# Rounds taken in pairs, a ring of weights and paced gathers in a field-interaction tower

**Profile.** How to read it: one execution, slowest core, us unless ns; L and a number is a source line. 1 busy time by engine, 2 the same in 40 slices (tenths; PEclk the granted TensorE clock), 3 DMA queues, 4 the chain that set the end, 5 groups by cost and what they waited for, 6 DMA issues and landing times.

```text
span 986.6 us, 10125 instructions
## 1 busy us (share of the span) xinstructions
PE 799.9 (81%) x3792; PEld 288.6 (29%) x3792; DVE 594.7 (60%) x512; ACT 196.1 (20%) x333; POOL 589.2 (60%) x612
## 2 busy tenths in 40 slices
PE   0403276888788899999888899999888899999969
PEld 0101122232223333333233333333333333333313
DVE  0000345756767766668677666678686565787940
ACT  1201122122022221321122212230222213210001
POOL 6777367455758766677768576677787566210110
PEclk9956579989999999999999999999999899999979
DMA  9411035576949836697779366679697365875970
GB/s 326 141 26 27 13 65 108 123 148 124 183 90 191 165 76 125 122 180 156 146 144 192 75 139 128 123 141 190 123 192 146 68 129 114 167 148 118 185 157 0
DMA packets 33272, 128.61 MB, mean 130 GB/s; under 512 B 10500, under 2 KB 11268, under 8 KB 20168
## 3 DMA queue, kind: packets, MB, share of 16 engines
q0 software_dynamic: 30208, 117.48, 59.3%
q1 hardware_dynamic: 3016, 10.50, 2.9%
HBM read 27.26 MB, written 0.01 MB: 28 GB/s over the span
## 4 chain that ended last, share of the span: by engine, by line
PE 47%; POOL 18%; DMA 11%; issue 10%; another core or an unknown queue 9%; DVE 3%; ACT 1%; DVEq 0%; POOLq 0%
PE main_ps L313 25%; POOL emb L228 15%; DMA prod<-prod 11%; PE z_ps L337 10%; PE x_ps L368 7%; DVE prod L401 3%; POOL prod L240 3%; PE x_ps L293 2%; PE main_ps L368 2%; PE main_ps L314 1%; ACT quad_t L435 1%; ACT e_t L424 0%; DMA idx<-in_ids 0%; DMA emb<-in_tbl,idx 0%
## 5 line engine op out<-in xcount | busy, mean ns | idle before, releaser
L401 DVE TENSOR_TENSOR prod<-main_ps,quad_t 128x1024 f32<-128x1024 f32 x448 | 523.9, 1217 | 234.3 <-PE main_ps L314 171.3
L228 POOL DMA_INDIRECT emb<-in_tbl,idx x512 | 495.6, 968 | 190.2 <-issue 150.4
L313 PE MATMUL main_ps<-e_t,w_sb 64*128 64x512 f32 x1024 | 507.5, 633 | 88.5 <-issue 44.5
L314 PE MATMUL main_ps<-e_t,w_sb 64*128 64x512 f32 x1024 | 507.5, 633 | 0.0
L313 PEld LDWEIGHTS main_ps<-e_t,w_sb 64*128 64x128 f32 x1024 | 187.2, 195 | 361.0 <-issue 233.2
L337 PE MATMUL z_ps<-prod,const_sb 128*32 128x512 f32 x1280 | 170.5, 623 | 63.5 <-DMA prod<-prod 61.9
L240 POOL DMA_DIRECT2D prod<-prod x96 | 93.4, 973 | 170.4 <-DVE prod L401 167.3
L314 PEld LDWEIGHTS main_ps<-e_t,w_sb 64*128 64x128 f32 x1024 | 187.2, 195 | 0.0
L401 DVE TENSOR_TENSOR prod<-main_ps,e_t 128x1024 f32<-128x1024 f32 x64 | 78.0, 1218 | 119.6 <-PE main_ps L314 48.2
L424 ACT ACTIVATE e_t<-x_ps 128x512 f32<-128x512 f32 x64 | 38.3, 598 | 557.3 <-PE x_ps L293 416.2
L435 ACT ACTIVATE quad_t<-x_ps 32x512 f32<-32x512 f32 x224 | 131.4, 586 | 2.7
(11 more groups left out here) (11 smaller groups left out, 25.0 us busy)
## 6 DMA issues: line engine op xcount, KB each, us to landing
prod<-prod POOLq DMA_DIRECT2D x96, 1024.0 KB
emb<-in_tbl,idx POOLq DMA_INDIRECT x512
w_sb<-in_w SPq DMA_DIRECT2D x5, 1280.0 KB
w_sb<-in_w SPq DMA_DIRECT2D x1, 1024.0 KB
z_sb<-in_ctx SPq DMA_DIRECT2D x64, 2.0 KB
w_sb<-in_w SPq DMA_DIRECT2D x1, 512.0 KB
w_sb<-in_w SPq DMA_DIRECT2D x1, 448.0 KB
w_sb<-in_w SPq DMA_DIRECT2D x1, 384.0 KB
```

The lines of the kernel that those rows point to most:

```text
L228: pool.indirect_dma_start(out=emb[:, n % G_SLOTS, s, odd * EMBED:(odd + 1) * EMBED], out_offset=None, in_=tables[f], in_offset=bass.Indire ...
L313: nc.tensor.matmul(main_ps[:, slot, :], w_sb[LOW, u, :], even[LOW, 0, :], start=True, stop=True)
L314: nc.tensor.matmul(main_ps[:, slot + 1, :], w_sb[UP, u, :], odd[UP, 0, :], start=True, stop=True)\
L401: nc.vector.tensor_tensor(prod[:, s:s + 2, :], main_ps[:, slot:slot + 2, :], e_q, ALU.mult)\
```

**Timings so far.**

| what | value |
|---|---|
| median of 3 runs | 987.6 us (983.28 to 991.99) |
| the profiled execution | 988.42 us, span 986.6 us |
| PE (matmul) busy | 799.9 us, 81% |
| DVE busy | 594.7 us, 60% |
| ACT busy | 196.1 us, 20% |
| POOL busy | 589.2 us, 60% |
| chain that ended last | PE 47%, POOL 18%, DMA 11%, issue 10%, unknown releaser 9% |
| one gather on POOL | 0.94 us, with 0.30 us before the next |
| PE from one unit's start to the next, at full clock | 0.86 us |
| starts of DVE's second to fourth product | 47.13, 58.33 and 69.53 us |
| DMA share of 600 to 900 us, by hundreds | 0.77, 0.71, 0.67 |
| moved by DMA | 128.61 MB, of it read from HBM 27.26 MB |

**Computes.**

```python
e = stack([tbl_f[ids[:, f]] for f in range(32)], axis=1)      # 2048 x 32 x 64, tables of 1000 to 125000 rows
p, q = e[:, ids_x, :], e[:, ids_y, :]                         # the 496 pairs of fields i < j
z = einsum('bpj,bpj->bp', einsum('bpi,pij->bpj', p, w), q)    # one 64 x 64 matrix for each pair: 2048 x 496
h = concatenate([z, dense_ctx], axis=1)                       # 2048 x 512
h = maximum(h @ W_top1 + b_top1, 0.0)                         # 512 wide
h = maximum(h @ W_top2 + b_top2, 0.0)                         # 256 wide
y = h @ W_top3
```

**Patch.** TensorE now does eight units in a row (two rounds) and then the sums of the two rounds in front of them. The products have 16 slots instead of 12. The weights lie in a ring of 64 units, loaded in parts of eight, four times over, instead of all 128 units once. A gather of duo n waits until duo n - 2 is transposed for n below 10, n - 3 below 16, and n - 6 after that. In rounds without a fold GpSimd also waits for the round's products once pacing has begun. The transfers of the context and the output follow the list of events, and the last layer has a buffer of its own.

```diff
--- before.py
+++ after.py
@@ -17,6 +17,11 @@
 GATHERS = 16 * 2 * SUBS
 
 
+def ahead(n):
+
+    return 2 if n < 10 else 3 if n < DUOS else G_SLOTS
+
+
 def pair_index(i, j):
     return i * (FIELDS - 1) - i * (i - 1) // 2 + j - i - 1
 
@@ -61,12 +66,11 @@
 FIRST_OF_QUAD = [min((u for u, (k, _, q) in enumerate(UNITS) if k == "low" and q == Q), default=-1) for Q in range(QUADS)]
 FINAL_OF_QUAD = [max((u for u, (k, _, q) in enumerate(UNITS) if k == "high" and q == Q), default=-1) for Q in range(QUADS)]
 ROUNDS_KT = ROUNDS // KTILES
-W_PARTS = [(a, min(a + 16, NUNIT)) for a in (0, 1, 3, 6, 10, 15, 21)] + [(a, a + 20) for a in (28, 48, 68, 88, 108)]
-W_PARTS = [(a, b) for (a, _), (b, _) in zip(W_PARTS, W_PARTS[1:] + [(NUNIT, 0)])]
+W_SLOTS, W_PART = 64, 8
+W_PARTS = W_SLOTS // W_PART
 MAIN = 3
-P_SLOTS = 12
-PAST = 2
-LAG = 4
+P_SLOTS = 16
+TURN = 2
 E_SLOTS = 8
 Q_SLOTS = 8
 G_SLOTS = 6
@@ -124,13 +128,14 @@
         for u in range(NUNIT):
             ev += due.get(t * NUNIT + u, [])
             ev.append(("unit", t, u))
-            if u % ROUND == LAG - 1:
-                r = t * ROUNDS + u // ROUND - PAST
-                if r >= 0:
-                    ev.append(("reduce", r // ROUNDS, r % ROUNDS))
-                    if r % ROUNDS_KT == ROUNDS_KT - 1:
-                        ev.append(("z", r // ROUNDS, r % ROUNDS // ROUNDS_KT))
-    ev += [("reduce", TILES - 1, ROUNDS - k) for k in range(PAST, 0, -1)] + [("z", TILES - 1, KTILES - 1)]
+            if u % (TURN * ROUND) == TURN * ROUND - 1:
+
+                for r in range(t * ROUNDS + u // ROUND + 1 - 2 * TURN, t * ROUNDS + u // ROUND + 1 - TURN):
+                    if r >= 0:
+                        ev.append(("reduce", r // ROUNDS, r % ROUNDS))
+                        if r % ROUNDS_KT == ROUNDS_KT - 1:
+                            ev.append(("z", r // ROUNDS, r % ROUNDS // ROUNDS_KT))
+    ev += [("reduce", TILES - 1, ROUNDS - k) for k in range(TURN, 0, -1)] + [("z", TILES - 1, KTILES - 1)]
     return ev + [("mlp", TILES - 1, n) for n in range(MLP_STEPS)]
 
 
@@ -161,13 +166,12 @@
         emb = sb("emb", [P, G_SLOTS, SUBS, P])
         e_t = sb("e_t", [P, E_SLOTS, TILE])
         quad_t = sb("quad_t", [P, Q_SLOTS, 2, TILE])
-        w_sb = sb("w_sb", [P, NUNIT, P])
+        w_sb = sb("w_sb", [P, W_SLOTS, P])
         prod = sb("prod", [P, 2 * P_SLOTS, TILE])
+        y_sb = sb("y_sb", [1, TILE])
         z_sb = sb("z_sb", [P, KTILES, TILE])
         h1 = sb("h1", [P, HID1 // P, TILE])
         h2 = sb("h2", [P, HID2 // P, TILE])
-
-        y_sb = h1[0:1, 0, :]
         w1_sb = sb("w1_sb", [P, KTILES, HID1])
         w2_sb = sb("w2_sb", [P, HID1 // P, HID2])
         w3_sb = sb("w3_sb", [P, HID2 // P])
@@ -182,7 +186,7 @@
         mlp_in = sem("mlp_in")
         ctx_in = sem("ctx_in")
         idx_in = [sem("idx_first"), sem("idx_rest")]
-        w_in = [sem(f"w_in{k}") for k in range(len(W_PARTS))]
+        w_in = [sem(f"w_in{k}") for k in range(W_PARTS)]
         gathered = [sem(f"gathered{s}") for s in range(G_SLOTS)]
         transposed = sem("transposed")
         kept = sem("kept")
@@ -190,7 +194,7 @@
         mains = sem("mains")
         products = sem("products")
         folded = sem("folded")
-        dma_folded = [sem(f"dma_folded{k}") for k in range(3)]
+        dma_folded = [sem(f"dma_folded{k}") for k in range(4)]
         reduced = sem("reduced")
         z_out = sem("z_out")
         mlp_ps = sem("mlp_ps")
@@ -220,8 +224,9 @@
                 if n == DUOS and k == 0:
                     pool.wait_ge(idx_in[1], 16)
                     pool.nop(nofuse=True)
-                if n >= G_SLOTS and k == 0:
-                    pool.wait_ge(transposed, n - G_SLOTS + 1)
+                if n >= ahead(n) and k == 0:
+
+                    pool.wait_ge(transposed, n - ahead(n) + 1)
                     pool.nop(nofuse=True)
                 odd, s = divmod(k, SUBS)
                 f = 2 * m + odd
@@ -238,19 +243,24 @@
                 pool.wait_ge(products, NUNIT * t + ROUND * (r + 1))
                 pool.nop(nofuse=True)
                 pool.dma_start(prod[:, s:s + 4, :].rearrange("p a n -> p (a n)"), prod[:, s + 4:s + 8, :].rearrange("p a n -> p (a n)"),
-                               accum_op=ALU.add).then_inc(dma_folded[n % 3], 16)
+                               accum_op=ALU.add).then_inc(dma_folded[n % 4], 16)
 
             todo = [(n, k) for n in range(TILES * DUOS) for k in range(2 * SUBS)]
-            seen = G_SLOTS
+            seen = 0
             for kind, t, n in EVENTS:
                 if kind == "duo":
-                    seen = duo_number(t, n) + 1 + G_SLOTS
+                    seen = duo_number(t, n) + 1
                 elif kind == "unit" and n % ROUND == ROUND - 1:
-                    room = len([g for g in todo if g[0] < seen])
-                    for _ in range(min(room, POOL_GATHERS if t or n > 10 * ROUND else room)):
+                    paced = t > 0 or n > 10 * ROUND
+                    room = len([g for g in todo if g[0] < seen + ahead(g[0])])
+                    for _ in range(min(room, POOL_GATHERS) if paced else room):
                         gather(*todo.pop(0))
                     if n // ROUND in DMA_FOLDS:
                         fold(t, n // ROUND)
+                    elif paced:
+
+                        pool.wait_ge(products, NUNIT * t + n + 1)
+                        pool.nop(nofuse=True)
             for s in range(G_SLOTS):
                 pool.wait_ge(gathered[s], GATHERS * (TILES * DUOS // G_SLOTS))
 
@@ -258,26 +268,32 @@
         def _(sp):
             sp.dma_start(idx[:, 0, :], ids[:, 0, :]).then_inc(idx_in[0], 16)
             sp.dma_start(const_sb[:, :], const).then_inc(const_in, 16)
-            for k, (a, b) in enumerate(W_PARTS):
-                sp.dma_start(w_sb[:, a:b, :], wsrc[:, a:b, :]).then_inc(w_in[k], 16)
-                if k == 6:
-                    sp.dma_start(idx[:, 1:, :], ids[:, 1:, :]).then_inc(idx_in[1], 16)
+            def load_weights(n):
+
+                if n >= W_PARTS:
+                    sp.wait_ge(mains, W_PART * (n - W_PARTS + 1))
+                a, s = W_PART * n % NUNIT, W_PART * (n % W_PARTS)
+                sp.dma_start(w_sb[:, s:s + W_PART, :], wsrc[:, a:a + W_PART, :]).then_inc(w_in[n % W_PARTS], 16)
+
+            for n in range(W_PARTS):
+                load_weights(n)
+            sp.dma_start(idx[:, 1:, :], ids[:, 1:, :]).then_inc(idx_in[1], 16)
             for dst, src in ((w1_sb, w1), (w2_sb, w2)):
                 sp.dma_start(dst[:, :, :], src).then_inc(mlp_in, 16)
             for dst, src in ((w3_sb, w3), (b1_sb, b1), (b2_sb, b2)):
                 sp.dma_start(dst[:, :], src).then_inc(mlp_in, 16)
-            for t in range(TILES):
-                for kt in range(KTILES):
-                    if CTX_ROWS[kt]:
-
-                        sp.wait_ge(z_out, KTILES * t + kt + 1)
-                    for row, f in CTX_ROWS[kt]:
-                        sp.dma_start(z_sb[row:row + 1, kt, :], ctx_t[f:f + 1, t * TILE:(t + 1) * TILE]).then_inc(ctx_in, 16)
-                if t > 0:
-                    sp.wait_ge(evicted, EVICTED["mlp", t - 1, MLP_STEPS - 1])
-                    sp.dma_start(out[:, (t - 1) * TILE:t * TILE], y_sb).then_inc(y_out, 16)
-            sp.wait_ge(evicted, EVICTED["mlp", TILES - 1, MLP_STEPS - 1])
-            sp.dma_start(out[:, (TILES - 1) * TILE:], y_sb).then_inc(y_out, 16)
+            for kind, t, n in EVENTS:
+                if kind == "unit" and n % W_PART == W_PART - 1 and NUNIT * t + n + W_SLOTS < NUNIT * TILES:
+                    load_weights((NUNIT * t + n) // W_PART + W_PARTS)
+                elif kind == "z":
+                    if CTX_ROWS[n]:
+
+                        sp.wait_ge(z_out, KTILES * t + n + 1)
+                    for row, f in CTX_ROWS[n]:
+                        sp.dma_start(z_sb[row:row + 1, n, :], ctx_t[f:f + 1, t * TILE:(t + 1) * TILE]).then_inc(ctx_in, 16)
+                elif kind == "mlp" and n == MLP_STEPS - 1:
+                    sp.wait_ge(evicted, EVICTED["mlp", t, n])
+                    sp.dma_start(out[:, t * TILE:(t + 1) * TILE], y_sb[:, :]).then_inc(y_out, 16)
             sp.wait_ge(y_out, 16 * TILES)
 
         @block.tensor
@@ -301,17 +317,17 @@
                             pe.wait_ge(kept, (DUOS - 2) * t + DUOS - d)
                         else:
                             pe.wait_ge(evicted, EVICTED["duo", t, d])
-                for k, (a, _) in enumerate(W_PARTS):
-                    if t == 0 and u == a:
-                        pe.wait_ge(w_in[k], 16)
+                if u % W_PART == 0:
+                    n = (NUNIT * t + u) // W_PART
+                    pe.wait_ge(w_in[n % W_PARTS], 16 * (n // W_PARTS + 1))
                 done = NUNIT * t + u - MAIN + 1
                 if done > 0:
 
                     pe.wait_ge(products, done)
                 slot = 2 * ((NUNIT * t + u) % MAIN)
```

(13 more changed lines are left out.)

**Outcome.** New time over old: 0.9815, so faster.

The kernel after takes 964.23 us (959.9 to 970.67, 10 runs) against 986.01 us for the one before. The ratio is 0.9815, with a 95% interval of 0.9769 to 0.986. The profiled execution took 963.89 us, with a span of 962.1 us. Some executions of a kernel run in a slower state, so every ratio and interval here compares the others alone, and a ratio can differ from that of the two medians.

The account below looks back on a forecast made before the run. Once the kernel runs steadily, TensorE was taken to set the pace, with the first 125 us held up by late wake-ups. The sum was 987.6 - 30 - 12 + 6 + 5 = 957; predicted 955 us, range 915 to 992.

Parts of the forecast that it names:

- the unknown waits at the start: First 125 us: chain waits of 40.37 and 32.18 us without known releaser, read as late wake-ups while GpSimd gathers far ahead.
- The start: First 125 us, TensorE nearly idle: holding GpSimd's gathers to two duos ahead was to bring back 30 of 72.5 us.
- The ring: Weights' queue: reading the weights four times moves 25 MB more beside the folds, counted as 5 us lost.
- The credit for fewer fold waits: TensorE's 61.9 us of fold waits: more slack before sums and half the matmul switches, counted as 12 us gained.
- eight units in a row run into VectorE: Pairs of rounds: units take 0.86 us on TensorE, 1.155 on VectorE; up to 1 us per pair, counted as 6 in all.
- The rival that was named: Every tile: held-back GpSimd falls behind with gathers and folds, TensorE waits more, 1,010 us; slower by over 1% given 0.15.

**Why the time fell by 22 us, and why the parts were sized wrongly.**

**The main cause is the pacing of the gathers.** With the pacing alone put into the old kernel it took 952.21 us against 987.06, ratio 0.9602 (0.955 to 0.9654). With everything but the pacing it took 985.38 us, ratio 0.9983 (0.9935 to 1.0031). By the count of products, 28.4 us of the pacing's gain are there at the end of the first tile (304.6 instead of 333.0 us).

**The mechanism was read rightly in the main.** The prediction took the unknown waits at the start for wake-ups that come late while GpSimd gathers without a pause. In the old kernel GpSimd issued 80 gathers back to back, from 3.62 to 103.53 us, and ScalarE started on the fourth duo 35.7 us after TensorE had begun to transpose it at 45.05. Held to two duos ahead in the new kernel, that time was 14.7 us. Held to one, with 3.3 us or more of pause after every eight gathers, it was 1.2 us, hardly more than the transposition itself, and no unknown wait was left in the first 100 us. Less weight traffic at the start was no cure: with the ring of weights alone ScalarE took that duo at 73.00 us instead of 80.73, and the kernel's time did not change (ratio 1.0017, 0.9975 to 1.0059).

What was late can be told more closely: every late start is that of an engine that waits for TensorE. These rows are from the old kernel's timelines of VectorE and, where ACT stands, of ScalarE.

```profile
47.13 1.22 DVE L401 TENSOR_TENSOR prod<-main_ps,quad_t 128x1024 f32<-128x1024 f32 x1 [13.27 <-remote]
58.33 1.23 DVE L401 TENSOR_TENSOR prod<-main_ps,e_t 128x1024 f32<-128x1024 f32 x1 [9.97 <-remote]
69.53 1.23 DVE L401 TENSOR_TENSOR prod<-main_ps,quad_t 128x1024 f32<-128x1024 f32 x1 [9.98 <-remote]
80.73 0.60 ACT L424 ACTIVATE e_t<-x_ps 128x512 f32<-128x512 f32 x1 [40.39 <-remote]
91.93 1.23 DVE L401 TENSOR_TENSOR prod<-main_ps,e_t 128x1024 f32<-128x1024 f32 x1 [21.17 <-remote]
103.14 1.23 DVE L401 TENSOR_TENSOR prod<-main_ps,quad_t 128x1024 f32<-128x1024 f32 x1 [9.98 <-remote]
```

The six starts lie 11.2 us apart, which is the time of about nine gathers of 1.25 us, and stand in the order in which TensorE did the work they wait for: the second, third and fourth unit, done by 42.8 us, the fourth transposition, done by 45.8, then the fifth and sixth unit. So TensorE's completions were handed on one after the other, one in 11.2 us. With the ring of weights alone they are again 11.2 us apart, in the same order, from 50.6 to 106.6 us. What TensorE itself waited for came on time: its fifth unit began at 81.38, as ScalarE's copy ended at 81.33.

GpSimd was hit as well, by its own wait for a transposition. In the old kernel's timeline of GpSimd:

```profile
102.59 0.94 POOL L228 DMA_INDIRECT emb<-in_tbl,idx  x1 [0.30 <-issue]
116.54 0.95 POOL L228 DMA_INDIRECT emb<-in_tbl,idx  x1 [13.01 <-remote]
```

GpSimd stopped at 103.53 for the fifth transposition, which TensorE had begun at 95.22 for 1.11 us. It went on only at 116.54, so the delay outlives the gathering: by 13.0 us after 80 gathers in a row, and by 6.9 us after 40 in the new kernel. That looks like a backlog that grows with the number of gathers; what it consists of was not found. The loading of instructions is not it: the trace has one packet on each of the two instruction queues in the first 125 us. The Trainium skill, SBUF — State Buffer, section Who interferes with whom, knows one contention between engines, that of VectorE and GpSimd for a shared pair of ports. That cannot be the whole of it here, since ScalarE, which that section gives ports of its own, was 35 us late. Whether the number of gathers outstanding or the unbroken issue matters was not told apart: holding them to one duo ahead changes both.

**The start was credited 5 us too little.** The prediction credited 30 us to the pacing. Pacing alone gained 35 us by the medians, 28 in the first tile. The rest of that gain, about 7 us, lies behind it, in these two traces nearly all in the fourth tile (195.9 us instead of 201.8). The wait for products in rounds without a fold was never tried by itself, so its share is open.

**The ring cost nearly twice what was counted.** The prediction counted 5 us for 25 MB more. Put on top of the pacing, the ring took the old kernel from 952.21 to 962.11 us, measured in two series of executions; within one series, ring and 16 slots together took it from 952.21 to 960.65. That is 8 to 10 us. The transfer engines' share in 300 to 500 us rose from 0.69 to 0.78, and TensorE's waits before its sums rose from 76.7 to 93.7 us. The likely reason is that single folds landed later, though the mean load left room; when each fold landed was not measured, so this is a reading and not shown. The Trainium skill, DMA: Bandwidth & Descriptors, section Issuing engines are not separate DMA queues, says that transfers issued by ScalarE, SyncE or GpSimd run on the same 16 transfer engines and interleave; these numbers agree with it.

**The credit for fewer fold waits was not earned.** The prediction counted 12 us. The line of fold waits did fall, from 61.9 to 45.5 us, but that is not time gained. With all of the change except the pairs of rounds the kernel took 960.65 us; with the pairs, 964.23. By the traces the pairs removed 42 us of waits before the sums and brought 27 us of waits before the main products and 20 us of busy time. Some of the 42 us is a single wait of 15.7 us in the first tile, for a fold that GpSimd issued behind 16 gathers. Pauses also cost clock: eight selector matmuls took 1.87 us after a wait of 2.10 us, 1.07 us without. The ratios against the old kernel are 0.9704 (0.9656 to 0.9753) without the pairs and 0.9815 (0.9769 to 0.986) with them, from different series. So the pairs gained nothing, and cost 0.4% by the medians and 1% by the ratios.

**That eight units in a row run into VectorE was seen rightly and priced at half.** The prediction counted 6 us, because the transposition in the middle of most pairs lets VectorE catch up. In the new kernel's timeline of TensorE the eighth unit of a run, at 672.04, starts late:

```profile
671.40 0.59 PE L329 MATMUL main_ps<-e_t,w_sb 64*128 64x512 f32 x1
672.04 0.69 PE L329 MATMUL main_ps<-e_t,w_sb 64*128 64x512 f32 x1
673.10 2.78 PE L353 MATMUL z_ps<-prod,const_sb 128*32 128x512 f32 x24
```

Two starts lie 0.64 us apart where 0.43 is the rule, 0.2 us for the pair. Over 64 pairs that would be 13 us, an estimate from this one pair. The waits that the trace puts down to VectorE before main products give the same size: 8.3 us with single rounds, 20.3 with pairs, 12 us more.

So the forecast of 955 us was near the measured 964 in part by luck. Its sum gave 30 us to the pacing and 1 us of gain to all the rest together (12 for the folds, less 6 for VectorE and 5 for the ring). Measured were 35 us of gain from the pacing and 12 us of loss from the rest. The two errors, 5 and 13 us, have opposite signs, and most of what is left of them is the difference between the sum of 957 and the measured time.

The rival that was named, GpSimd falling behind with gathers and folds when it is held back, did not decide the time: in the first 150 us GpSimd issued 108 instructions instead of 109. It came about once, though. With the pacing alone TensorE stood for 16.9 us, up to 135.57 us, before a fold that GpSimd had issued 18 us after its products were done, behind 16 gathers. In the old kernel no wait for a fold was longer than 6.9 us. A fold put ahead of such a run of gathers was not tried.

**What to carry to other kernels.**

A wait in the chain without a known releaser, while one engine issues small transfers in an unbroken run, is a reason to pause that engine, even if nothing in the program makes the others wait for it. Put the late starts of all engines in one list: if they are evenly spaced and stand in the order of one producer's work, it is that producer's completions that are late, and not the engines that start. Run ahead by as little as the consumer needs: two duos (952 us) beat six (987), and one (962) was no better than two. Do not let a transfer that others wait for queue behind a run of gathers. Test each part of a bundled change alone, for here one part gained 35 us and the others took back 12. A wait that shrinks in the list is a gain only if the waits of the same engine before its other work, and its busy time, do not rise.

**What the runs showed of the hardware.**

While GpSimd issued gathers at 1.25 us each for 100 us, the starts that wait for TensorE came 11.2 us apart and in TensorE's order: VectorE at 47.13, 58.33 and 69.53 us, ScalarE at 80.73, VectorE at 91.93 and 103.14, though the first four of these pieces of work were done by 45.8 us. An issue from GpSimd takes 0.94 us and moves little (26 to 27 GB/s in 50 to 100 us), and VectorE was busy for 3.7 of these 50 us, so neither transfer load nor a busy VectorE explains it. The first three duos, whose transpositions began at 35.08 us at the latest, were still taken within 1.2 us of the transposition's end; the units done from 40.1 us on were late. The delay lasted 13.0 us beyond 80 gathers in a row and 6.9 us beyond 40. Pauses of 3.3 us or more after every eight gathers were enough to keep it away.
